# Graph-attention block on one core: four edge tiles innermost in the one-hots, register loads moved, x loaded in two parts, key columns made on GpSimd

## The edit

One-hots: `oh`, `iota16` and the view of the keys put four edge tiles innermost, where there were two, so TensorE reads a one-hot at a step of four elements. The registers of a block (its rounds and where its five windows begin) are read in `load_ranges`, for blocks 1 to 4 behind the one-hots of the block before, and no longer inside the loop; the window keys of the next block are made there too, without a wait behind them. `centre_wkv` and the `vs_add` of blocks change places. x is loaded as 120 and 5 partitions, the edges follow it, and other loads are reordered, with a semaphore for each. GpSimd casts the edges and makes `key1` and the last key column. The zero matmuls that close a block's sums have 8 columns instead of 512 and 128.

```diff
--- before.py
+++ after.py
@@ -25,6 +25,7 @@
 
 N, D = 625, 256
 NT, TP = 5, 125
+XP = 120
 KC = D // 128
 H, C = 4, 64
 EDGES = 20000
@@ -115,7 +116,7 @@
 
 
         NEARLY = 3
-        oh = attn_w13[0:TP, 0:WPT * OC * WT].bitcast(fp16).rearrange("p (j u g c t) -> p j u g c t", j=WPT, u=2, g=WT // 2, t=2)
+        oh = attn_w13[0:TP, 0:WPT * OC * WT].bitcast(fp16).rearrange("p (j u g c t) -> p j u g c t", j=WPT, u=2, g=WT // 4, t=4)
         keys = attn_w13[0:TP, 5120:5120 + (NW + 1) * ET // 2].bitcast(fp16).rearrange("p (w t) -> p w t", t=ET)
 
         QKV_MEM = attn_w13[:, 0:ATT]
@@ -131,7 +132,7 @@
         P = [ER[0:TP, a:a + 128] for a in (1250, 1378, 1506, 1634, 1122)]
         dstf = ER[0:TP, 0:160]
         srcf = ER[0:TP, 160:320]
-        iota16 = ER[0:TP, 320:320 + OC].bitcast(fp16).rearrange("p (c t) -> p c t", t=2)
+        iota16 = ER[0:TP, 320:320 + 2 * OC].bitcast(fp16).rearrange("p (c t) -> p c t", t=4)
         cwin = ER[0:NW, 832:832 + 2 * ET + 2 + MAXR]
         dsti = ER[0:TP, 1174:1334].bitcast(i32)
         srci = ER[0:TP, 1334:1494].bitcast(i32)
@@ -190,6 +191,7 @@
         mn2 = sb("mn2", [TP, 20])
         den2 = sb("den2", [TP, 20])
         rt = sb("rt", [TP, 864])
+        srcb = rt[0:TP, 640:800]
         gmm = rt[0:GP, 0:4].rearrange("p (m k) -> p m k", m=2)
         gmw = rt[0:GP, 4:4 + 4 * NW].rearrange("p (m k w) -> p m k w", m=2, k=2)
         hit = rt[0:NW, 104:104 + 3 * ET].rearrange("p (k t) -> p k t", k=3)
@@ -210,6 +212,8 @@
 
         ld_x, ld_ident, ld_groups, ld_const, ld_edges, ld_gnn, ld_mix, ld_ffn, ld_rows = (
             sem(n) for n in ("ld_x", "ld_ident", "ld_groups", "ld_const", "ld_edges", "ld_gnn", "ld_mix", "ld_ffn", "ld_rows"))
+        ld_bqk, ld_bvs, ld_wkv, ld_iota, ld_cwin = (sem(n) for n in ("ld_bqk", "ld_bvs", "ld_wkv", "ld_iota", "ld_cwin"))
+        keys_done, key_base = sem("keys_done"), sem("key_base")
         ld_w, ld_late, xg_emptied = sem("ld_w"), sem("ld_late"), sem("xg_emptied")
         ld_pad, acc_emptied, acc_stored = sem("ld_pad"), sem("acc_emptied"), sem("acc_stored")
         link_dve, link_pool = sem("link_dve"), sem("link_pool")
@@ -276,7 +280,7 @@
 
 
 
-        VS_TILES = ((0, 0), (0, 0), (0, 2), (2, 4), (4, NT))
+        VS_TILES = ((0, 2), (0, 0), (2, 3), (3, 4), (4, NT))
         KV_TILES = ((0, 0), (0, 2), (2, 3), (3, 4), (4, NT))
 
 
@@ -287,18 +291,20 @@
 
         @block.sync
         def _(sp):
-            sp.dma_start(X, x.rearrange("(i p) c -> p i c", p=TP)).then_inc(ld_x, 16)
+            xt = x.rearrange("(i p) c -> p i c", p=TP)
+            sp.dma_start(X[0:XP], xt[0:XP]).then_inc(ld_x, 16)
+            sp.dma_start(X[XP:TP], xt[XP:TP]).then_inc(ld_x, 16)
+            sp.dma_start(edgesg, edge_groups).then_inc(ld_groups, 16)
+            sp.dma_start(srci, edge_src).then_inc(ld_edges, 16)
+            sp.dma_start(dsti, edge_dst).then_inc(ld_edges, 16)
             sp.dma_start(cf[:, :], c_f32).then_inc(ld_ident, 16)
-            sp.dma_start(edgesg, edge_groups).then_inc(ld_groups, 16)
-            sp.dma_start(crow[:, :], c_row).then_inc(ld_groups, 16)
-            sp.dma_start(dsti, edge_dst).then_inc(ld_edges, 16)
-            sp.dma_start(srci, edge_src).then_inc(ld_edges, 16)
-            sp.dma_start(iota16, c_iota.partition_broadcast(TP)).then_inc(ld_edges, 16)
-            sp.dma_start(cwin, c_win).then_inc(ld_edges, 16)
+            sp.dma_start(cwin, c_win).then_inc(ld_cwin, 16)
             sp.dma_start(wgnn, w_gnn).then_inc(ld_gnn, 16)
-            sp.dma_start(bqk[:, :], b_gnn_qk).then_inc(ld_gnn, 16)
-            sp.dma_start(bvs, b_gnn_vs.partition_broadcast(TP)).then_inc(ld_gnn, 16)
-            sp.dma_start(wkv, w_mix_kv).then_inc(ld_mix, 16)
+            sp.dma_start(bqk[:, :], b_gnn_qk).then_inc(ld_bqk, 16)
+            sp.dma_start(iota16, c_iota.partition_broadcast(TP)).then_inc(ld_iota, 16)
+            sp.dma_start(wkv, w_mix_kv).then_inc(ld_wkv, 16)
+            sp.dma_start(bvs, b_gnn_vs.partition_broadcast(TP)).then_inc(ld_bvs, 16)
+            sp.dma_start(crow[:, :], c_row).then_inc(ld_bvs, 16)
             sp.dma_start(wmq, w_mix_q).then_inc(ld_mix, 16)
             sp.dma_start(wmo, w_mix_out).then_inc(ld_mix, 16)
             sp.dma_start(rowv, rows[0:3, :].partition_broadcast(TP)).then_inc(ld_rows, 16)
@@ -385,7 +391,19 @@
             pool.wait_ge(var1, 1)
             nc.gpsimd.tensor_tensor(rstd[:, 0:NT], v_eps[:, 0:NT], powm[:, 0:NT], ALU.pow).then_inc(rstd1, 1)
 
-            pool.wait_ge(ld_gnn, 48)
+            pool.wait_ge(ld_edges, 32)
+            nc.gpsimd.tensor_copy(srcf, srci)
+            link(nc.gpsimd.tensor_copy(dstf, dsti))
+            link(nc.gpsimd.tensor_scalar(srca, srcf, float(WB), 0.0, ALU.is_ge, ALU.add))
+            for a in range(2, WA):
+                link(nc.gpsimd.tensor_scalar(srcb, srcf, float(WB * a), 0.0, ALU.is_ge, ALU.add))
+                link(nc.gpsimd.tensor_tensor(srca, srca, srcb, ALU.add))
+            nc.gpsimd.tensor_scalar(key1, dstf, float(WA), 0.0, ALU.mult, ALU.add)
+            link(nc.gpsimd.tensor_scalar(srcb, srca, float(WB), 0.0, ALU.mult, ALU.add))
+            link(nc.gpsimd.tensor_tensor(key1, key1, srca, ALU.add))
+            nc.gpsimd.tensor_tensor(keys[:, NW, :], srcf, srcb, ALU.subtract).then_inc(key_base, 1)
+
+            pool.wait_ge(ld_bqk, 16)
             nc.gpsimd.tensor_scalar(bqk[:, 0:2], bqk[:, 0:2], -1.0 / 8.0, 0.0, ALU.mult, ALU.add).then_inc(bq_scaled, 1)
 
             for i in range(NT):
@@ -398,7 +416,7 @@
                                         ALU.mult).then_inc(kv_normed, 1)
 
             pool.wait_ge(ld_rows, 32)
-            pool.wait_ge(ld_x, 16)
+            pool.wait_ge(ld_x, 32)
             link(nc.gpsimd.tensor_tensor(beta, beta, bout, ALU.add))
             for i in range(NT):
                 nc.gpsimd.tensor_tensor(x1[:, i, :], X[:, i, :], beta, ALU.add).then_inc(xb_done, 1)
@@ -710,7 +728,7 @@
                                        start=True, stop=True)
             ins.then_inc(span_ps, 1)
 
-            pe.wait_ge(ld_gnn, 48)
+            pe.wait_ge(ld_gnn, 16)
             pe.wait_ge(xnT_done, NT)
             for j in range(8):
                 m, (a, b) = j // 2, HALVES[j % 2]
@@ -723,26 +741,30 @@
             seq = pe.alloc_register("pe_groups")
             pe.reg_mov(seq, 0)
 
-            def zeros(start):
-                nc.tensor.matmul(ps[:, 0, :], zero16[:, 0:128], zero16, start=start, stop=not start)
-                return nc.tensor.matmul(ps[:, 1, 0:128], zero16[:, 0:128], zero16[:, 0:128], start=start, stop=not start)
+            def zeros():
+                nc.tensor.matmul(ps[:, 0, :], zero16[:, 0:128], zero16, start=True, stop=False)
+                nc.tensor.matmul(ps[:, 1, 0:128], zero16[:, 0:128], zero16[:, 0:128], start=True, stop=False)
+
+            def closed():
+                nc.tensor.matmul(ps[:, 0, 0:8], zero16[:, 0:128], zero16[:, 0:8], start=False, stop=True)
+                return nc.tensor.matmul(ps[:, 1, 0:8], zero16[:, 0:128], zero16[:, 0:8], start=False, stop=True)
 
             def count(b):
 
                 rounds = pe.value_load(rangei[0:1, NW + b:NW + b + 1], min_val=1, max_val=MAXR)
                 if b:
                     pe.wait_ge(cnt_done, 2 * b)
-                zeros(True)
+                zeros()
                 with pe.Fori(0, rounds):
                     done = pe.snap(seq, min_val=0, max_val=NW * MAXR)
                     for j in range(WPT):
                         pe.wait_ge(oh_built, done + (j + 1))
                         for k in range(WT):
-                            ins = nc.tensor.matmul(ps[:, j // 4, 128 * (j % 4):128 * (j % 4) + WB], oh[:, j, 0, k // 2, :, k % 2],
-                                                   oh[:, j, 1, k // 2, 0:WB, k % 2], start=False, stop=False)
+                            ins = nc.tensor.matmul(ps[:, j // 4, 128 * (j % 4):128 * (j % 4) + WB], oh[:, j, 0, k // 4, :, k % 4],
+                                                   oh[:, j, 1, k // 4, 0:WB, k % 4], start=False, stop=False)
                         ins.then_inc(oh_used, 1)
                     pe.reg_add(seq, seq, WPT)
-                zeros(False).then_inc(cnt_ps, 1)
+                closed().then_inc(cnt_ps, 1)
 
             def mix_kv(i):
 
@@ -786,7 +808,7 @@
                     pe.wait_ge(sq_done, NT - 1)
                     gnn_S(0)
                 count(b)
-            pe.wait_ge(ld_mix, 48)
+            pe.wait_ge(ld_mix, 32)
             pe.wait_ge(sq_done, NT)
             pe.wait_ge(vs_done, NT)
 
@@ -1162,10 +1184,10 @@
                 link(ins)
                 return nc.vector.tensor_scalar(v_eps[:, 0:NT], mv[:, :, 1], EPS, None, ALU.add)
 
-            dve.wait_ge(ld_x, 16)
+            dve.wait_ge(ld_x, 32)
             stats(X).then_inc(var1, 1)
 
-            dve.wait_ge(ld_groups, 32)
+            dve.wait_ge(ld_groups, 16)
             nc.vector.tensor_reduce(gmm[:, 0, :], edgesg, AX.X, ALU.min)
```

(62 more changed lines are left out.)

## What the kernel has to compute

```python
N, D, E = 625, 256, 20000                      # nodes, width, edges (sorted by dst)
xn = layernorm(x)
# graph attention, 4 heads of 64, over 20000 edges
q, k, v = (xn @ W + b for W, b in ((Wq, bq), (Wk, bk), (Wv, bv)))
alpha = einsum('ehc,ehc->eh', q[dst], k[src]) / 8
a = segment_softmax(alpha, dst)
agg = segment_sum(a * v[src], dst) + xn @ Wskip + bskip
x = x + layernorm(gelu(agg)) * gamma + beta_ln + mix(xn)     # mix: 8 heads, normalised k and v, dots over the nodes
# then a feed-forward block: causal attention (rope), router, top 2 of 8 experts
x = x + ffn(x)
```

## Baseline

| | |
|---|---|
| time, median of 3 (us) | 381.22 |
| the profiled execution: its own time / its span (us) | 378.81 / 377.0 |
| busy: PE / PEld / DVE / ACT / POOL (us) | 319.5 / 216.7 / 203.7 / 123.1 / 69.4 |
| chain that ended last: PE / DVE / issue / DVEq / DMA | 53% / 21% / 8% / 6% / 4% |
| idle of DVE before the first one-hot of blocks 0 to 4 (us) | 2.70, 2.95, 1.82, 1.87, 1.75 |
| one-hots of blocks 0 to 4, start (us) | 24.31, 42.06, 56.38, 71.50, 85.42 |
| one-hots of blocks 0 to 4, length of the ten (us) | 9.31, 9.47, 10.16, 9.09, 8.02 |
| casts of the edges on DVE (us from, to) | 14.62, 15.00 |
| key columns on DVE (us from, to) | 17.60, 19.54 |
| one count matmul / one weight load of it, median (ns) | 218 / 98 (pipelined: 32 matmuls end within 2.22 us) |

### Profiler output for the unedited kernel

One profiled execution on the slowest core, in us unless ns is written; L12 is line 12 of the kernel. 1 busy time (PEld: TensorE's weight loads), 2 busy tenths in 40 slices (PEclk: granted clock), 3 DMA queues, 4 the chain that ended last, 5 costly groups with the idle time before them and its releaser, 6 DMA issues.

```text
span 377.0 us, 5725 instructions
## 1 busy us (share of the span) xinstructions
PE 319.5 (85%) x1721; PEld 216.7 (57%) x1722; DVE 203.7 (54%) x577; ACT 123.1 (33%) x268; POOL 69.4 (18%) x74
## 2 busy tenths in 40 slices
PE   0494986978799999787999999779899999999980
PEld 0263353444577676564455566656677777777760
DVE  0869689889543665865956876784121212221210
ACT  1131222132444444826344545421222322222310
POOL 1100034412710000002100103454012211112211
PEclk9999698789699999969999999967999999999996
DMA  3973991101380874000592001113021121121213
GB/s 104 311 193 106 315 265 46 35 6 28 103 373 6 237 232 128 1 0 2 223 429 91 8 8 41 39 49 86 25 42 28 30 40 28 28 42 28 31 25 82
DMA packets 24869, 36.70 MB, mean 97 GB/s; under 512 B 5787, under 2 KB 22364, under 8 KB 23552
## 3 DMA queue, kind: packets, MB, share of 16 engines
q1 hardware_dynamic: 21696, 33.43, 27.6%
q0 software_dynamic: 3152, 3.01, 5.3%
HBM read 25.68 MB, written 9.82 MB: 94 GB/s over the span
## 4 chain that ended last, share of the span: by engine, by line
PE 53%; DVE 21%; issue 8%; DVEq 6%; DMA 4%; ACT 4%; POOL 1%; POOLq 1%; SPq 1%; ACTq 0%
PE ps L1090 15%; PE ps L1109 8%; DVE attn_w L1240 6%; PE ps L773 4%; DVEq L1234 4%; PE ps L842 4%; PE ps L862 3%; PE ps L1022 3%; DMA attn_w<-x_in 2%; PE ps L1098 2%; PE ps L690 2%; ACT CM L519 2%; PE ps L952 1%; DVE ss L1262 1%; PE ps L963 1%
## 5 line engine op out<-in xcount | busy, mean ns | idle before, releaser
L1090 PE MATMUL ps<-attn_w,CM 128*128 (+1 forms) x208 | 63.9, 450 | 1.4 <-ACT CM L642 0.8
L1240 DVE TENSOR_TENSOR attn_w<-ER,attn_w 125x1024 f16<-125x1024 f16 x50 | 46.0, 989 | 11.2 <-issue 11.1
L1568 DVE TENSOR_TENSOR CM<-ps,ER 128x341 f32<-128x341 f32 x26 | 13.3, 513 | 66.0 <-ACT ER L654 66.0
L1090 PEld LDWEIGHTS ps<-attn_w,CM 128*128 128x128 f32 x208 | 38.2, 189 | 17.9 <-issue 1.9
L448 POOL DMA_INDIRECT acc_scratch<-attn_w,slot_id x13 | 20.3, 1563 | 90.1 <-DVE attn_w L1577 86.9
L654 ACT ACTIVATE ER<-ps 128x341 f32<-128x341 f32 x26 | 11.9, 456 | 76.5 <-PE ps L1090 76.5
L1109 PE MATMUL ps<-W,CM 128*128 x156 | 36.0, 379 | 0.4 <-ACT CM L660 0.4
L1109 PEld LDWEIGHTS ps<-W,CM 128*128 128x128 f32 x156 | 29.5, 190 | 6.5 <-issue 0.7
L1371 DVE CUSTOM_DVE_ANT_0 ER<-ps,attn_w 125x625 f32<-125x625 f32 x20 | 16.1, 808 | 26.5 <-PE ps L773 26.5
L478 ACT ACTIVATE ER<-ER,mn 125x625 f32<-125x625 f32 x20 | 16.3, 817 | 33.3 <-DVE mn L1371 33.3
L773 PE MATMUL ps<-attn_w 64*125 64x512 f32 (+1 forms) x80 | 26.8, 488 | 0.0
(11 more groups left out here) (229 smaller groups left out, 533.2 us busy)
## 6 DMA issues: line engine op xcount, KB each, us to landing
attn_w<-w SPq DMA_DIRECT2D x8, 1364.0 KB, 10.2
xg_scratch<-attn_w SPq DMA_DIRECT2D x1, 5289.0 KB, 20.1
W<-w SPq DMA_DIRECT2D x16, 256.0 KB
CM<-xg_scratch SPq DMA_DIRECT2D x14, 129.0 KB, 2.0
attn_w<-CM SPq DMA_DIRECT2D x25, 61.0 KB
W<-w SPq DMA_DIRECT2D x16, 85.0 KB
W<-w_gnn SPq DMA_DIRECT2D x1, 1024.0 KB
W<-w_mix_kv SPq DMA_DIRECT2D x1, 1024.0 KB, 9.6
```

The lines of the kernel that those rows point to most:

```text
L1090: ins = nc.tensor.matmul(ps[:, 2 * j + g, 0:HH], xTb[:, u, k, :], w, start=(k == 0), stop=(k == KC - 1))
L1240: ins = nc.vector.tensor_tensor(oh[:, j, u, :, :, :], iota16.unsqueeze(1).to_broadcast([TP, WT // 2, OC, 2]), both[:, u, :, :].unsqueeze(2 ...
```

## On the chip

Faster: a run takes 3.4% less time than it did.

| | before | after |
|---|---|---|
| time, median of 4 (us) | 380.81 (380.37 to 381.61) | 368.45 (366.22 to 368.70) |
| the profiled execution: its own time / its span (us) | 378.81 / 377.0 | 368.53 / 366.7 |
| x landed, first instruction on it (us) | 9.18 | 6.69 |
| first one-hot (us) | 24.31 | 25.34 |
| product of k and v begins (us) | 100.68 | 88.43 |

The ratio is 0.966 (95% interval 0.9618 to 0.9702): 12.4 us faster. Executions more than 1.5% above the fastest of their kernel are left out of every ratio. The prediction was 361.7 us, 19.5 us faster, with a range of 354 to 371.

What follows compares the result with a forecast made beforehand. The prediction took VectorE to set the pace until about 98 us. Its terms, 4 + 1 - 2 + 13.5 + 7 = 23.5 us, less 4 us coming back, gave 19.5 us off: 361.7 us, range 354 to 371.

Steps and rivals of the forecast that it cites:

- x in two parts: Start of VectorE's chain: x in 120 + 5 partitions spreads over nearly all DMA engines, about 4 us off the path.
- The one-hots: VectorE's 50 one-hots, 0.8 to 1.0 us from start to start: runs of four bring 0.65 us, 13.5 us off.
- loads hoisted behind the one-hots: VectorE before the one-hots of blocks 1 to 4: 8.4 us idle shrinks to about 1, 7 us off.
- The key columns on GpSimd: Start of the kernel: two casts and the key columns, 2.3 us of the timeline, move to GpSimd; counted as 1 us gained.
- The four more register loads: Block 0 on VectorE: all registers read before its first one-hot, loads at 0.3 us or more, 2 us lost.
- TensorE's step: TensorE reads the one-hots at a doubled step; its 0.07 us a count matmul was expected to stay.
- the strongest way to be slower: TensorE's 200 count matmuls and weight loads each 0.2 us longer, 40 us, mostly in the path: about 395 us; slower 0.03.
- What came back: 4 us taken back for ScalarE's 5.73 us wait for block 0's count stores and TensorE's work as limit in places.

## Afterwards

### Why the prediction was right in its direction and too large by 7 us

**What made the kernel faster.** Two things of about equal size, both on VectorE between the first one-hot and the product of k and v. The first is the layout. With two edge tiles innermost again and all else as changed, the kernel took 375.6 us for 368.4, or 0.9855 of the unchanged kernel's time for 0.966: some 7 us. The second is the order of the work: the window keys of the next block are made right behind the one-hots and ahead of the additions, so that VectorE still has work while its sequencer waits for them, reads registers and starts a block. With keys made last again, a wait behind them and the registers read in the loop, the kernel took 374.1 us (0.986), where registers in the loop alone gave 368.1 (0.9654): 6 us by the times, 8 by the ratios. The two come to 13 to 15 us, against 12.4 us gained in all and 1.0 us lost at the start. No kernel without both was run, so how they add up isn't shown. Nor were x in two parts, the order of the loads, the shorter closing matmuls or the place of the additions run alone.

**The one-hots: right that they get faster, wrong for which and by how much.** The prediction read a start every 0.8 to 1.0 us and reckoned with 0.65 us for every one, 13.5 us in all. No one-hot had that pace. The traces show 602 ns for the windows whose keys start on a 4-byte word, before and after alike, and 1135 ns before, 868 ns after for the 12 windows whose first edge tile is odd. So only 24 of 50 operations gain, 0.267 us each: 6.4 us. The busy time fell by 8.2 us, since before the change two more operations had lost some 0.85 us each while GpSimd's 125x512 multiplication ran. That the start address is the cause was shown by laying the key columns two bytes further on: fast and slow windows changed places, all 25. The mean of 0.92 us (46.0 us over 50) was a mixture of two paces, and the spread of 677 to 2057 ns stood beside it. The Trainium skill, "VectorE: DVE Perf Modes", section "Mode 2×_1P — pack two bf16 into one 32-bit read", asks for 16-bit data, step 1 and a start on 4 bytes for two elements a cycle. This case agrees: 1024 elements in 602 ns on a word, 1135 ns off it with runs of two. With runs of four off it the measured 868 ns lies between.

**The registers: the gap went, but not by the step named.** The prediction put 7 us on loads hoisted behind the one-hots. Put back into the loop they cost nothing that could be told (368.1 us), and blocks 3 and 4 still followed without a gap. What makes the gap is that the sequencer waits for the last instruction in front of the block before it loads. In the kernel before, the load of block 3's rounds started at 69.7 us, when the last window key had ended, and VectorE was idle until 71.50. With the keys ahead of the additions and the loads in the loop, they started at 60.8 and 61.9 us while VectorE worked until 62.28.

**The start: three terms, all too kind.** x in two parts was put at 4 us and brought, together with the new order of the loads behind it, 2.5 (9.18 to 6.69 us). The key columns on GpSimd were put at 1 us gained and lost about 1: VectorE waited 2.81 us for them, and with the columns back on VectorE the first one-hot started 1.2 us sooner. The four more register loads were put at 2 us and cost 2.5 to 2.8 (the idle time before the first one-hot was 5.21 us; 2.70 before the change, 2.37 with only the loads put back into the loop). The prediction's sum at the first one-hot was 3 us gained; measured is 1.0 us lost. That is 4 of the 7 us; the other 3 lie behind the first one-hot, where 16.5 us were forecast (13.5 + 7 - 4) and 13.3 came, the one-hots being the term that was furthest off. On the DMA the mechanism held. The Trainium skill, "DMA: Bandwidth & Descriptors", section "Why a DMA increments its semaphore by 16 and not by 1", says that a transfer uses the largest number of engines up to 16 that divides its slowest dimension. By that rule it is 5 for 125 partitions and 15 for 120. A DMA share of 0.33 between 6 and 7 us in the kernel before, when only packets of x's size moved, agrees with 5 of 16.

**TensorE's step: missed, and nearly free.** The prediction expected the count matmuls to stay at 70 ns; at a step of 8 bytes they came every 120 ns, 10 us more in all. It also named as the strongest way to be slower that each would take 0.2 us longer and that most would show. Neither size nor place was right. With TensorE's reads alone put back to a step of 4 bytes (the counts are then wrong, but the matmuls are as many and as large) the counts ended 5.1 us sooner and the product of k and v started only 0.4 us sooner (88.07 us), as it waited for GpSimd's scaling of the last tile. The time didn't move that could be told (364.1 to 369.6 us, and 372.9 in the profiled execution). The Trainium skill, "SBUF — State Buffer", section "Specifications (TRN2)", has two hits in a line of 16 bytes as enough for full bandwidth, which 8-byte steps give; by that rule the step would be free. The measurement differs: 70 to 120 ns a matmul.

**What came back: near the 4 us by luck.** The prediction took 4 us back for ScalarE's wait for the count stores and for TensorE as the limit in places. From the first one-hot to the product, VectorE's one-hots lost 8.2 us, and the gaps before blocks 1 to 4, 8.4 us, are gone: 16.6 in all. 13.3 us came, so 3.3 came back. ScalarE's wait for the stores was 1.62 us in the changed kernel (5.73 before) and held VectorE up nowhere in this stretch. What did is a new wait of 2.21 us for ScalarE's squares of k and v, another of 0.90 us, and one operation that took 0.77 us longer. TensorE did become busy without a pause (35.5 of 35.7 us), but faster matmuls moved the product by 0.4 us only.

**The clock: a term that the prediction hadn't.** Before, while VectorE kept TensorE waiting, the granted clock was 0.82 between 54.6 and 100.7 us; in the changed kernel, where TensorE was busy 35.5 of 35.7 us, it was 1.00. With the window keys made last it was 0.83 again. So part of the 7 and of the 6 us is clock and not work. The runs don't separate the two, as in the experiments that made TensorE wait (two tiles innermost, keys last) its clock was lower too. The one-hots brought only about half of what was forecast; that the total still came within 7 us of it probably rests in part on the clock, which no run shows by itself.

### What to carry to other kernels

Look at single operations before pricing a group: a mean with a wide spread may be two paces, and here the address of the source (an odd f16 index) chose between them. To close a gap ahead of a loop, put what the loop waits for ahead of other queued work (some 6 us here); moving the loads themselves brought nothing. A cost that appears on one engine (10 us of matmuls) may be free where another chain ends at the same place, so find what the next common point waits for before counting it.

### What the runs showed of the hardware that wasn't expected

- A `tensor_tensor` of 125x1024 f16 with one source repeated in short runs: 602 ns when the runs start on 4 bytes. When they start between: 1135 ns with runs of two and 868 ns with runs of four.
- One-hots back to back can shut GpSimd out. In the changed kernel's block 3 its 125x16 `tensor_scalar`, 0.20 us when VectorE is elsewhere, took 7.82 us and ended only after the block's last one-hot; in block 4 its 125x512 multiplication took 7.04 us instead of 1.05. It isn't always so: in block 2 of the same kernel that multiplication took 1.67 us, and one one-hot 0.85 us more. Before the change the two took 0.73 us (beside the window keys) and 1.32 us (beside the first one-hots of the block, one of which took 0.85 us more). What decides which of the two engines waits wasn't tried. The Trainium skill, "GPSIMD Engine Reference", section "Key points", says that GpSimd shares its SBUF interfaces with VectorE and contends with instructions of two SBUF inputs; the trace agrees, and shows that the contention can last as long as the row of one-hots.
- Count matmuls (f16, 125 columns) came every 70 ns with both operands at a step of 4 bytes and every 120 ns at 8, and their weight loads went from 98 to 117 ns. Which operand makes it wasn't tried.
